# Turning the second row group by DMA transposes in a fused cross-attention and ternary feed-forward kernel

### What does this kernel compute?

```python
def _quantize(W):
    gamma = jnp.mean(jnp.abs(W))
    return jnp.clip(jnp.round(W / (gamma + EPS)), -1.0, 1.0)

x = x + memory_of(ctx, layernorm(x), conv_w, conv_b)   # shifted rows, one strided convolution over 72 rows
z = layernorm(x)
h = relu(z @ quantize(W1).T + b1)                      # 512 -> 2048
x = x + h @ quantize(W2).T + b2                        # 2048 -> 512
```

### What was edited?

The second group's fp32 rows are no longer turned by TensorE. ScalarE rounds each normalised tile to fp16 in row layout (`row_hi`), VectorE subtracts that from the fp32 rows into a second fp16 tile (`row_lo`), and the SyncE queue turns both with DMA transposes from SBUF to SBUF, eight of 128x512 fp16 (128 KB) each, in the order hi 0, lo 0, hi 1, lo 1 and so on. The first waits until TensorE has read the first group's parts out of the same tiles (`z_ready`). `layer1(1, 0)` waits for all eight. The first group is turned as before.

```diff
@@ sync
+            sp.wait_ge(z_ready, CF)
+            for t in range(T):
+                sp.wait_ge(row_hi_ready, t + 1)
+                sp.dma_start_transpose(xt_hi[:, :, t * P:(t + 1) * P], row_hi[:, t, :]).then_inc(rows_turned[t], DMA)
+                sp.wait_ge(row_lo_ready, t + 1)
+                sp.dma_start_transpose(xt_lo[:, :, t * P:(t + 1) * P], row_lo[:, t, :]).then_inc(rows_turned[t], DMA)
+
@@ scalar
+            def row_first_parts(t):
+
+                act.wait_ge(xln_ready, T + t + 1)
+                nc.scalar.activation(row_hi[:, t, :], xs[:, 1, t, :], ACT.Copy).then_inc(row_hi_ready, 1)
+
@@
             for t in range(T):
-                first_parts(1, t, ps[(t + 1) % 2])
+                row_first_parts(t)
@@ vector
+            def row_second_parts(t):
+                dve.wait_ge(row_hi_ready, t + 1)
+                nc.vector.tensor_tensor(row_lo[:, t, :], xs[:, 1, t, :], row_hi[:, t, :], ALU.subtract).then_inc(
+                    row_lo_ready, 1)
@@
             more_w2(CF)
             for t in range(T):
-                second_parts(1, t, ps[(t + 1) % 2])
+                row_second_parts(t)
@@ tensor, layer1
                 if c == 0:
 
-                    pe.wait_ge(xt_ready, (g + 1) * T)
                     if g == 0:
+                        pe.wait_ge(xt_ready, T)
                         pe.wait_ge(w1_half_quant, 1)
+                    else:
+                        for t in range(T):
+                            pe.wait_ge(rows_turned[t], 2 * DMA)
@@
             for c in range(CF):
                 layer2_first(c)
-                if c == CF - 4:
-
-                    turn(1, 0, ps[1])
-                    turn(1, 1, ps[0])
-                if c == CF - 2:
-                    for t in range(2, T):
-
-                        pe.wait_ge(xt_ready, T + t - 1)
-                        turn(1, t, ps[(t + 1) % 2])
```

More of the change, by code:

```diff
@@ L104, in xattn_ffn_program @@
         xt_lo = sb("xt_lo", [P, CD, G], F16)
+        row_hi = sb("row_hi", [P, T, D], F16)
+        row_lo = sb("row_lo", [P, T, D], F16)
         h_hi = sb("h_hi", [P, CF, G], F16)
@@ L187, in xattn_ffn_program @@
         xt_ready = sem("xt_ready")
+        row_hi_ready = sem("row_hi_ready")
+        row_lo_ready = sem("row_lo_ready")
+        rows_turned = [sem(f"rows_turned{t}") for t in range(T)]
         nmr_ready = sem("nmr_ready")
@@ L324, in abs_sum_w2 @@
                                      accum_out=wsum[:, 1, j:j + 1]).then_inc(abs_summed[1], 1)
+            def row_first_parts(t):
+                act.wait_ge(xln_ready, T + t + 1)
+                nc.scalar.activation(row_hi[:, t, :], xs[:, 1, t, :], ACT.Copy).then_inc(row_hi_ready, 1)
             def first_parts(g, t, bank):
                 act.wait_ge(x_turned, g * T + t + 1)
-                if g == 1 and t == 0:
-                    act.wait_ge(z_ready, CF)
                 nc.scalar.activation(xt_hi[:, :, t * P:(t + 1) * P], bank[:, :].rearrange("p (c g) -> p c g", c=CD),
```

### What does the profiler show before the change?

One profiled execution on the slowest core, in us unless ns is written; L12 is line 12 of the kernel. 1 busy time (PEld: TensorE's weight loads), 2 busy tenths in 40 slices (PEclk: granted clock), 3 DMA queues, 4 the chain that ended last, 5 costly groups with the idle time before them and its releaser, 6 DMA issues.

```text
span 156.7 us, 1881 instructions; the slowest of 8 cores (151.7 to 156.7 us)
## 1 busy us (share of the span) xinstructions
PE 133.7 (85%) x690; PEld 67.1 (43%) x690; DVE 110.4 (70%) x208; ACT 65.5 (42%) x110; POOL 69.0 (44%) x49
## 2 busy tenths in 40 slices
PE   0007559999999999799987989999999999999993
PEld 0005358734444442244432345444444444444582
DVE  0379299588889996999899996787788766520110
ACT  3001878139995999300000024777767730000000
POOL 3000980199999619999997000000000000499000
PEclk9999956879999999999999999999999999999999
DMA  5999999999997706000000000000000000003811
GB/s 148 200 295 297 321 290 380 322 297 297 304 405 280 274 15 253 4 0 0 0 0 4 0 0 0 0 2 4 0 0 0 0 0 0 4 0 142 274 52 67
DMA packets 5530, 19.32 MB, mean 123 GB/s; under 512 B 753, under 2 KB 1009, under 8 KB 4626
## 3 DMA queue, kind: packets, MB, share of 16 engines
q1 hardware_dynamic: 5522, 19.22, 38.5%
HBM read 17.12 MB, written 2.10 MB: 123 GB/s over the span
## 4 chain that ended last, share of the span: by engine, by line
PE 49%; DVE 27%; DMA 9%; ACT 8%; SPq 2%; issue 2%; POOL 2%; DVEq 0%
PE ph L721 21%; PE po L747 13%; DMA w_raw<-w 9%; DVE w_q L495 8%; DVE bn L408 4%; DVE h_lo L501 4%; PE po L815 3%; DVE w_q L488 3%; ACT w_q L323 2%; PE ph L697 2%; PE ps L692 2%; ACT h_hi L350 2%; ACT h L354 2%; PE ph L734 2%; PE ps L815 2%
## 5 line engine op out<-in xcount | busy, mean ns | idle before, releaser
L275 POOL TENSOR_SCALAR neg<-w_raw,thr 128x512 f16<-128x512 f32 x28 | 50.1, 1807 | 12.1 <-DVE thr L464 12.1
L721 PE MATMUL ph<-xt_hi,w_q 128*128 128x512 f16 x128 | 49.4, 386 | 0.1
L721 PE MATMUL ph<-xt_lo,w_q 128*128 128x512 f16 x128 | 49.3, 385 | 0.0
L294 POOL TENSOR_TENSOR x<-x,b_all 128x512 f32<-128x512 f32 x8 | 9.8, 1266 | 50.2 <-DVE b_all L657 50.2
L501 DVE TENSOR_TENSOR h_lo<-h,h_hi 128x512 f16<-128x512 f32 x32 | 22.8, 715 | 9.0 <-ACT h L354 9.0
L350 ACT ACTIVATE h_hi<-ph,b_s 128x512 f16<-128x512 f32 x32 | 22.4, 701 | 13.9 <-PE ph L721 13.9
L354 ACT ACTIVATE h<-ph,b_s 128x512 f32<-128x512 f32 x32 | 22.4, 700 | 0.0
L721 PEld LDWEIGHTS ph<-xt_hi,w_q 128*128 128x128 f16 x128 | 12.7, 99 | 16.2 <-issue 1.4
L692 PE MATMUL ps<-ident 128*128 128x256 f16 x48 | 8.3, 348 | 12.7 <-DVE x L442 12.7
L721 PEld LDWEIGHTS ph<-xt_lo,w_q 128*128 128x128 f16 x128 | 12.6, 99 | 15.1 <-issue 0.8
L747 PE MATMUL po<-w_q,h_hi 128*128 128x512 f16 x48 | 18.2, 379 | 0.0
(11 more groups left out here) (82 smaller groups left out, 158.6 us busy)
## 6 DMA issues: line engine op xcount, KB each, us to landing
w_raw<-w SPq DMA_DIRECT2D x8, 512.0 KB, 14.8
w_raw<-conv_w SPq DMA_DIRECT2D x4, 1024.0 KB, 8.2
w_raw<-w SPq DMA_DIRECT2D x3, 1024.0 KB, 19.6
xs<-memory_rows SPq DMA_DIRECT2D x4, 512.0 KB, 14.3
x<-x_rows SPq DMA_DIRECT2D x4, 512.0 KB, 16.3
out_rows<-x SPq DMA_DIRECT2D x7, 256.0 KB, 2.7
w_raw<-w SPq DMA_DIRECT2D x4, 256.0 KB, 16.7
conv_rows<-window_rows SPq DMA_DIRECT2D x1, 256.0 KB, 15.9
```

What stands on the lines that cost most here:

```text
L275: nc.gpsimd.tensor_scalar(neg[:, n % NEG_RING, :], raw[:, c, :], thr[:, w, 1:2], None, ALU.is_lt).then_inc(ready, 1)
L294: nc.gpsimd.tensor_tensor(x1[:, g, t, :], x1[:, g, t, :], b2_all[:, :], ALU.add).then_inc(x1_biased, 1)
L721: last = nc.tensor.matmul(z_bank(g, c)[:, :], w1_q[:, c, k * P:(k + 1) * P], part[:, k, :], start=(k == 0 and part is xt_hi), stop=(k == C ...
```

### What were the times without the change?

| | |
|---|---|
| device time, median of 3 (lowest, highest) | 158.83 us (158.38, 159.00) |
| span of the profiled execution, slowest core (core 5) | 156.7 us |
| spans of the 8 cores in it | 151.7 to 156.7 us |
| TensorE busy | 133.7 us, 85% of the span |
| VectorE busy | 110.4 us, 70% |
| GpSimd busy | 69.0 us, 44% |
| ScalarE busy | 65.5 us, 42% |

### Did it help?

Slower: a run takes 5.4% more time than it did.

| | before | after |
|---|---|---|
| device time, median of 4 (lowest, highest) | 158.69 us (158.38, 159.00) | 167.16 us (166.80, 168.13) |
| ratio, 95% interval | | 1.0543 [1.0502, 1.0584] |
| span of the profiled execution, slowest core | 156.7 us (core 5) | 165.4 us (core 7), device time 167.31 us |
| second group's first layer begins, that core | 98.17 us | 105.11 us |

The change made the kernel 5.4% slower, 8.47 us. The two slowest cores can be laid side by side, since VectorE begins to normalise tiles 2 and 3 at 91.86 us in the one and at 91.93 us in the other.

A forecast was written before the change was run, and what follows sets the result against it. The prediction took TensorE to bound the stretch from the second group's first layer: 158.8 us + 7.1 us later start + 0.7 us clock = 166.6 us, 8 times in 10 between 160.3 and 175.5 us.

The forecast's parts named there:

- What bounds the stretch: Second group's first layer to 125 us: TensorE busy all 26.80 us, so a later start reaches the end almost whole.
- What is removed: Sixteen fp32 TensorE transposes: first eight run during a weight wait, last eight cost 0.87 us; TensorE free at about 97.3 us.
- When the low rows come: VectorE's subtractions after its last weights at 94.19 us: low rows at about 94.9, 95.5, 96.1 and 96.7 us.
- The queue: SyncE transposes: 94.9 + 2.0 landing + 7 x 1.2 us in series, last landing 105.3 us, start 7.1 us later.
- The clock: TensorE after the gap before the second group's first layer: possible lower clock, 0.7 us added.
- The other side: Transposes overlap fully, land in 1 us; TensorE starts at 97.7 us, time 158.3 us; faster by over 0.5% given 0.02.

### Why was the prediction right?

**The main cause.** The kernel took 167.16 us instead of 158.69 us mainly because TensorE starts the second group's first layer 7.0 us later. SyncE's queue issues the transposes one after another, each holding it for 1.24 us (1.27 us from the start of one to the start of the next, its pitch), and six of the eight are still to be issued behind the one of the first low row, for which it waits on VectorE until 94.87 us. With the eight transposes left out the kernel took 157.80 us, 0.6% less than before; with only the four high ones it took 158.97 us, within the noise of before (158.87 us); with the same bytes in four transposes instead of eight the first layer started 2.9 us earlier. The remaining 1.7 us are the low clock after the long wait: with TensorE kept busy through it, the work behind the start took 58.53 us, as before the change, and not 60.26 us.

**What bounds the stretch.** The prediction took TensorE to be the bound from that start to the end, so that a delay arrives whole. Right: from the start to the end every variant without a low clock took 58.52 to 58.54 us.

**What is removed.** It priced the removed TensorE transposes at 0.87 us, the second eight, and took the first eight to be free because TensorE waits for weights there. The second eight, core 5 of the kernel before:

```profile
95.47 1.04 PE L697 MATMUL ps<-ident,xs 128*128 128x128 f32 x8
96.34 0.38 PE L734 MATMUL ph<-w_q,h_hi 128*128 128x512 f16 x1
```

Right: without any transfer the start was 0.97 us earlier, and after the change TensorE still waits for the same weights (2.01 us where it had waited 0.90 us and turned for 1.12 us).

**When the low rows come.** 94.9 to 96.7 us, after VectorE's last weights. Right: the four subtractions ran from 94.16 to 96.65 us.

**The queue.** This was the largest term and rested on an estimate, since no transposing transfer stood in the trace: 2.0 us of landing, and seven more transposes of 1.2 us behind the first low one. The mechanism was right, and the sum, a last landing at 105.3 us, came within 0.3 us of the measured 104.97 us; but that closeness is luck, since two errors cancelled in it. Behind the first low transpose come six others, not seven (high 1, low 1 and so on to low 3). The pitch is 1.27 us and the landing 2.5 us: 94.87 + 6 x 1.27 + 2.48 = 104.97 us. With the right count and the estimated prices it would have been 104.1 us, 0.9 us too early.

The pitch comes from the issue on the queue and not from full DMA engines: the first transpose, with nothing else under way, also held the queue 1.25 us, every one on that core landed in 2.5 to 2.6 us, and the DMA engines were 42% busy. The Trainium skill, VectorE: DVE Perf Modes, section The three transpose paths, puts a 128x128 bf16 transpose at 390 ns on TensorE and 1309 ns through the DMA crossbar; the order of the two agrees here, where TensorE turned eight fp32 pieces in 0.87 us, but 1.24 us on the queue is for a transpose of four such pieces, and one of eight held it 1.26 to 1.29 us, so the price of the queue does not go by the piece. The Trainium skill, DMA: Bandwidth & Descriptors, section Issuing engines are not separate DMA queues, calls the time to initiate a DMA "usually small relative to the DMA itself". The runs show otherwise for this case: 1.24 us of issue in 2.5 us to landing, and with plain copies between the same tiles 0.64 us in 2.3 us.

**The clock.** The prediction added 0.7 us for a low clock after the gap. This term was mis-sized: on the slowest core the granted clock was 0.50 behind the wait for 3.4 us, its products came 0.43 us apart instead of 0.22 us, and it cost 1.7 us in the mean of the cores. With it and the 7.0 us of the later start the sum is 8.7 us, against a measured 8.47 us and a predicted 7.8 us.

**The other side.** The way to a small gain was transposes that overlap fully and land in 1 us. Neither held: the landing is 2.5 us. The transfers do overlap, one starting every 1.27 us, but the issues on the queue do not.

### What carries over to other kernels?

A DMA transpose is no free helper when the data come late: find the moment from which the queue is never free again (here the first low row, 94.87 us), count the instructions still to be issued behind that one, times the pitch (1.27 us for 128x512, 1.37 to 1.39 us for 128x1024), plus one landing (2.5 and 3.2 us), and compare it with the work left to hide it. The eight in this order moved the start by 7.0 us here, the four high ones alone by nothing; use few large ones, and put those whose inputs come first ahead of the others. If TensorE must wait several microseconds, add the low clock behind the wait, or keep it busy. Two remedies are not tested here: a second engine's queue for half of the transposes, and low rows made before VectorE's last weights.

### What was not expected of the hardware?

- A plain copy from SBUF to SBUF in 128-element runs holds the queue 0.64 us, where a 256 KB store of this kernel holds it 0.34 us (median of the first four on the same queue; 0.43 us for the next three). Eight such copies in series cost 4.8 us of time over the kernel before without turning anything (163.54 against 158.78 us, low clock included).
- The low clock needs no long wait, and does not always come during it. On core 1 of the kernel with plain copies TensorE waited 3.92 us, ran its first two products at the full rate, and then fell to half. In every kernel in which TensorE no longer turns the second group it waits 2.0 us for weights: the clock fell at its end or up to 1.1 us behind it on one core of eight without transfers, on one with the high ones first and on one with one transpose per tile, and on none of the other 53 of the 56 cores profiled.
- An earlier start can lengthen the low clock: with the high ones first, TensorE started 1.8 us earlier and lost 0.74 us of it to more products at half the clock. On the slowest core of either kernel the granted clock was 0.50 for about 6.8 us (101.9 to 108.7 us with the change, 102.6 to 109.4 us with the high ones first); TensorE started 3.2 us after the fall in the one and 1.6 us after it in the other.
